# Hybrid block on one core: attention with a gated delta rule, new instruction order and compact merge masks

## What was changed

The places of all stages are new, so every engine's program order is. In the places of a unit, ScalarE's steps of `dots` (its table load by hand) now come at 60.39, before `gating`'s Exp and Ln at 66.55; before, the Exp and Ln stood at 72.22 and `dots`' step at 83.32. Both Tanh steps of `out_gate` come at 16.23 and 17.19; they were at 20.12 and 98.88. The bank `PROD` is laid out with its two matrices one behind the other (a, c, i in place of c, a, i), and the merge of a level copies only the columns whose odd half the level touches: 256 columns of 512, with masks of that size from a new tile `odd_masks`, loaded at the start. The counts of the waits for the small loads rise from 8 to 9, and the places of the later layers' early steps (`EARLY_AT`) are new; neither is shown.

```diff
 PLACES = [
-    (-1, [58.15, 102.35, 122.95, 127.22, 128.21, 137.79]),
-    (0, [14.26, 37.38, 42.45, 50.03, 54.27, 57.85]),
-    (0, [38.69, 42.88, 57.55, 60.32, 73.5, 108.98]),
-    (0, [74.71, 74.71, 79.64, 83.32, 95.03]),
-    (0, [22.53, 62.02, 72.22, 72.22, 82.18, 88.37, 184.62]),
-    (1, [20.12, 98.88]),
...
-    (2, [12.23, 32.92]),
-    (2, [20.71, 26.69]),
+    (-1, [56.41, 97.22, 130.64, 133.58, 133.62, 140.07]),
+    (0, [12.07, 38.73, 41.79, 50.0, 51.46, 52.53]),
+    (0, [40.91, 47.54, 51.47, 55.67, 78.98, 111.18]),
+    (0, [58.06, 58.06, 58.06, 60.39, 66.39]),
+    (0, [18.34, 56.19, 56.19, 66.55, 75.78, 76.96, 208.67]),
+    (1, [16.23, 17.19]),
...
+    (1, [75.98, 109.05]),
+    (2, [26.84, 32.58]),
...
+        odd_masks = sa("odd_masks", [P, NL, NC * SUBB // 2])
...
-        view = psum[PROD][:, :].rearrange("p (c a i) -> p c a i", c=NC, a=2)
+        view = psum[PROD][:, :].rearrange("p (a c i) -> p a c i", c=NC, a=2)
...
-                            o, r = psum[PROD][quad(w), c * CH:(c + 1) * CH], R[s][:, :, c, b, u * SUBB:(u + 1) * SUBB]
+                            o, r = view[quad(w), :, c, :], R[s][:, :, c, b, u * SUBB:(u + 1) * SUBB]
                             if half > 1:
-                                o = o.rearrange("p (a n two t) -> p a n two t", a=2, two=2, t=half)[:, :, :, 1, :]
-                                r = r.rearrange("p a (n two t) -> p a n two t", two=2, t=half)[:, :, :, 1, :]
-                            else:
-                                o = o.rearrange("p (a i) -> p a i", a=2)
+                                o, r = (t.rearrange("p a (n two t) -> p a n two t", two=2, t=half)[:, :, :, 1, :]
+                                        for t in (o, r))
...
-                    dve.copy_predicated(DG[s][:, N_PART:A_PART + 1, :, :], spread(mask(1 + li), 1, 2).bitcast(I32),
-                                        view.rearrange("p c a i -> p a c i")).then_inc(na_set.sem)
+                    kept, made = (t.rearrange("p a c i -> p a (c i)").rearrange(
+                        "p a (n two t) -> p a n two t", two=2, t=half)[:, :, :, 1, :]
+                        for t in (DG[s][:, N_PART:A_PART + 1, :, :], view))
+                    upper = odd_masks[:, li, :].rearrange("p (n t) -> p n t", t=half)
+                    dve.copy_predicated(kept, spread(upper, 1, 2).bitcast(I32), made).then_inc(na_set.sem)
...
-                    act.activation(BZ[quad(w), :, :], view[quad(w), :, 0, :], ACT.Copy)
+                    act.activation(BZ[quad(w), :, :], view[quad(w), 0, :, :], ACT.Copy)
```

More of the change, by code:

```diff
@@ L354, in att_tensor @@
             pe.wait_ge(*n_out.at(TILES - 1))
-            pe.wait_ge(small_loaded.sem, 8 * 16)
+            pe.wait_ge(small_loaded.sem, 9 * 16)
             for c in range(T // CH):
@@ L474, in products @@
                     for b in range(NB):
-                        m = pe.matmul(psum[PROD][quad(2 * b), c * CH:(c + 1) * CH], block(kL[s], c, b, 0),
+                        m = pe.matmul(view[quad(2 * b), :, c, :], block(kL[s], c, b, 0),
                                       R[s][:, :, c, b, SUBB:CH])
@@ L636, in att_vector @@
             dve.tensor_scalar(neg_a[:, :], neg_a[:, :], -1.0, None, MUL).then_inc(a_ready.sem)
-            dve.wait_ge(small_loaded.sem, 8 * 16)
+            dve.wait_ge(small_loaded.sem, 9 * 16)
             dve.tensor_scalar(norm_w[:, :], norm_w[:, :], 0.5, None, MUL).then_inc(nw_halved.sem)
@@ L887, in att_scalar @@
             turn = Turn(PROJ)
-            act.wait_ge(small_loaded.sem, 8 * 16)
+            act.wait_ge(small_loaded.sem, 9 * 16)
             act.activation(neg_a[:, :], neg_a[:, :], ACT.Exp).then_inc(a_exp.sem)
@@ L1010, in products @@
                 for w in (0, 2):
-                    act.activation(BZ[quad(w), :, :], view[quad(w), :, 0, :], ACT.Copy)
+                    act.activation(BZ[quad(w), :, :], view[quad(w), 0, :, :], ACT.Copy)
                 for w in (0, 2):
-                    m = act.activation(ATd[s][quad(w), :, quad(w + 1)], view[quad(w), :, 1, :], ACT.Copy)
+                    m = act.activation(ATd[s][quad(w), :, quad(w + 1)], view[quad(w), 1, :, :], ACT.Copy)
                 m.then_inc(at_set.sem)
@@ L1269, in att_sync @@
             sp.dma_start(eye[:, :], a["eye"]).then_inc(eye_loaded.sem, 16)
-            for t, name in ((wfa, "wfa"), (wga, "wga"), (wb, "wb"), (masks, "masks")):
+            for t, name in ((wfa, "wfa"), (wga, "wga"), (wb, "wb"), (masks, "masks"), (odd_masks, "odd_masks")):
                 sp.dma_start(t[:, :, :], a[name]).then_inc(small_loaded.sem, 16)
@@ L1380, in hybrid_block @@
         dt_first_in, dtu_first_in, up_loaded, down_loaded = eye_loaded, x_loaded, small_loaded, mamba_loaded
-        DT_FIRST, DTU_FIRST, UP_LOADED, DOWN_LOADED = 16 + QS * 16, 16 + QS * 16, 8 * 16 + 16, 10 * 16 + 16
+        DT_FIRST, DTU_FIRST, UP_LOADED, DOWN_LOADED = 16 + QS * 16, 16 + QS * 16, 9 * 16 + 16, 10 * 16 + 16
         dA_set, dBu_set, h_set = tally("dA_set"), rq_set.after(NG, 1), d_set.after(NG, 1)
@@ L2407 @@
     unit, upper = masks[0].astype(np.float32), [m.astype(np.float32) for m in masks[1:]]
+    odd = [np.tile(m[:, np.arange(SUBB) // h % 2 == 1], (1, NC)) for m, h in zip(upper, LEVELS)]
     masks += [unit - m for m in upper] + [1.0 - unit]
@@ L2412 @@
         "masks": np.stack(masks, axis=1).astype(np.float32),
+        "odd_masks": np.stack(odd, axis=1).astype(np.float32),
         "head_w": heads,
```

## The program it belongs to

```python
q = silu(conv4(x @ Wq)); k = silu(conv4(x @ Wk)); v = silu(conv4(x @ Wv))
g = exp(-softplus(x @ Wfa @ Wfb + dt_bias) * exp(A_log))     # a gate for each channel of k
beta = sigmoid(x @ Wb)
q, k = l2norm(q) * DK ** -0.5, l2norm(k)
def step(S, inp):                        # one token; S is (batch, head, dk, dv)
    qt, kt, vt, gt, bt = inp
    S = S * gt[..., None]
    delta = (vt - einsum('bhk,bhkv->bhv', kt, S)) * bt[..., None]
    S = S + kt[..., None] * delta[:, :, None, :]
    return S, einsum('bhk,bhkv->bhv', qt, S)
o = rmsnorm(o) * norm_w * sigmoid(x @ Wga @ Wgb)
x = x + o @ Wo
```

## Where the time went without the edit

| what | value |
|---|---|
| median of 3 runs | 2524.63 us (2520.38 to 2527.91) |
| the profiled execution | 2524.74 us, span 2522.9 us |
| PE busy | 2184.5 us (87%) |
| DVE busy | 1933.8 us (77%) |
| ACT busy | 1773.7 us (70%) |
| POOL busy | 1226.5 us (49%) |
| chain that ended last | PE 42%, ACT 22%, DVE 17%, issue 13%, POOL 5% |

### Its profile

How to read it: one execution, slowest core, us unless ns; L and a number is a source line. 1 busy time by engine, 2 the same in 40 slices (tenths; PEclk the granted TensorE clock), 3 DMA queues, 4 the chain that set the end, 5 groups by cost and what they waited for, 6 DMA issues and landing times.

```text
span 2522.9 us, 83070 instructions
## 1 busy us (share of the span) xinstructions
PE 2184.5 (87%) x36016; PEld 1269.6 (50%) x36016; DVE 1933.8 (77%) x3028; ACT 1773.7 (70%) x3625; POOL 1226.5 (49%) x1008
## 2 busy tenths in 40 slices
PE   6689999999999999999999899988768877888777
PEld 3356666666666666665565566666323322323223
DVE  3778888788778887888787787886358789898981
ACT  2678788778887787877787877775654757656522
POOL 0445544544355434544343344443056587867860
PEclk8799999999999999999999999998879999999989
DMA  1000000000000000000000000001063062434400
GB/s 58 23 10 13 13 14 24 13 13 14 24 13 14 13 13 24 19 19 19 19 20 19 20 29 13 13 6 28 6 192 67 31 142 56 117 67 107 111 13 9
DMA packets 49820, 90.81 MB, mean 36 GB/s; under 512 B 7980, under 2 KB 17964, under 8 KB 48944
## 3 DMA queue, kind: packets, MB, share of 16 engines
q1 hardware_dynamic: 49456, 85.50, 12.9%
HBM read 74.71 MB, written 10.76 MB: 34 GB/s over the span
## 4 chain that ended last, share of the span: by engine, by line
PE 42%; ACT 22%; DVE 17%; issue 13%; POOL 5%; SPq 1%; DMA 1%; POOLq 0%; DVEq 0%; ACTq 0%
PE bank L383 7%; DVE cv L669 4%; PE bank L620 4%; DVE bank L1852 3%; PE bank L595 2%; POOL dBu L2220 2%; PE pair L588 2%; ACT cen L1113 2%; PE bank L454 2%; PE bank L487 2%; ACT UM L1022 2%; PE pair L582 2%; PE pair L567 2%; PE bank L547 2%; PE pair L1518 1%
## 5 line engine op out<-in xcount | busy, mean ns | idle before, releaser
L669 DVE SCALAR_TENSOR_TENSOR cv<-raw,taps,cv 128x1024 f32<-128x1024 f32 x288 | 378.9, 1315 | 19.6 <-ACT cv L923 19.2
L383 PE MATMUL bank<-xn,W 128*128 128x512 f32 x768 | 370.3, 606 | 0.4 <-ACT gate L976 0.4
L1204 POOL TENSOR_TENSOR kq<-kq,tot 128x512 f32<-128x512 f32 x128 | 230.0, 1797 | 204.6 <-PE bank L454 204.6
L2220 POOL TENSOR_TENSOR dBu<-dtu_wide,Bn 128x1024 f32<-128x1024 f32 x128 | 301.6, 2373 | 45.1 <-DVE bank L1852 24.8
L1181 POOL TENSOR_TENSOR R<-kq,gate 128x1024 f32<-128x1024 f32 x32 | 77.4, 2418 | 500.4 <-PE bank L595 478.7
L2106 ACT ACTIVATE bank<-dt_wide,m_A 128x512 f32<-128x512 f32 x256 | 172.5, 687 | 110.7 <-DVE hc L1860 72.3
L383 PEld LDWEIGHTS bank<-xn,W 128*128 128x128 f32 x768 | 134.1, 194 | 104.7 <-issue 104.0
L588 PEld LDWEIGHTS pair<-vT,kT 64*128 64x128 f32 x1024 | 78.3, 187 | 166.4 <-ACT vT L1085 107.9
L922 ACT ACTIVATE raw<-bank 128x512 f32<-128x512 f32 x192 | 114.2, 595 | 64.1 <-PE bank L383 62.1
L588 PE MATMUL pair<-vT,kT 64*128 64x128 f32 x1024 | 128.0, 327 | 32.1 <-ACT vT L1085 32.1
L1206 POOL TENSOR_TENSOR R<-R,tot 128x512 f32<-128x512 f32 x128 | 155.1, 1212 | 0.0
(11 more groups left out here) (302 smaller groups left out, 5666.3 us busy)
## 6 DMA issues: line engine op xcount, KB each, us to landing
dt_wide<-ssm_wide SPq DMA_DIRECT2D x60, 256.0 KB, 4.9
dtu_wide<-ssm_wide SPq DMA_DIRECT2D x60, 256.0 KB, 7.7
W<-in_head_w SPq DMA_DIRECT2D x32, 448.0 KB, 4.2
WO<-in_out_w SPq DMA_DIRECT2D x32, 192.0 KB, 2.4
ssm_wide<-hfa SPq DMA_DIRECT2D x8, 512.0 KB, 2.8
ssm_wide<-vc SPq DMA_DIRECT2D x8, 512.0 KB, 2.9
Bn<-ssm_rows SPq DMA_DIRECT2D x64, 64.0 KB, 4.9
Cn<-ssm_rows SPq DMA_DIRECT2D x64, 64.0 KB, 3.5
```

The lines of the kernel that those rows point to most:

```text
L383: m = pe.matmul(psum[bank][:, :], w[:, (kind * KT + k) * P:(kind * KT + k + 1) * P], xn[:, k, b, cols], start=k == 0, stop=k == KT - 1)
L669: dve.scalar_tensor_tensor(cv[m % 2][:, :, :], raw[m % 2][:, :, i:i + SEG], taps[:, h, KQV[n], i:i + 1], cv[m % 2][:, :, :], MUL, ADD).the ...
L1204: pool.tensor_tensor(Lv[:, :, 0, :], Lv[:, :, 0, :], spread(two[:, :, 1], 2, half), MUL).then_inc(up_l.sem)
L2220: pool.tensor_tensor(dBu[at % AHEAD][:, :, :], dtu_wide[n % 2][:, half * DT2:(half + 1) * DT2, :], spread(Bn[sg][:, :], 1, DT2), MUL).then ...
```

## On the chip

Change in run time: -2.3%.

The changed kernel takes 2465.43 us (median of 4 runs, 2463.65 to 2466.74) against 2525.12 us before (4 runs): ratio 0.9765, 95% interval 0.9748 to 0.9782, a gain of 59.7 us. Most of it arises in the attention units.

The account below looks back on a forecast made before the run. No engine alone was taken to fill the time; TensorE, the fullest, left about 122 us idle. A little over half of the loads' 77 us plus some of the merge made 47 us: 2478 us, between 2440 and 2508.

Parts of the forecast that it names:

- the sum of 47 us: Whole kernel: a little over half of the loads' 77 us plus some of the merge's 47 us, giving 2478 us.
- No engine fills the time, and TensorE's idle share is what can be won.: Attention units: TensorE is fullest, 370.8 of 400 us; its idle 29.2 us, about 122 us over 1670, can be won.
- Gating's two automatic loads of 1.283 us vanish, 77 us of ScalarE.: ScalarE, gating's Exp and Ln: each one's automatic table load, 30 times, vanishes because dots' load now comes earlier.
- They lie on the chain with 2.5 us a unit, so a little over half of the 77 us comes back.: ScalarE's queue within a unit: both loads stand in the chain of waits, 1.28 and 1.25 us, while TensorE waits.
- The merge saves 0.3 us each, 47 us of VectorE, and counts for little.: VectorE, between levels of products: merge falls from 727 to 420 ns; TensorE has other work there, so little is counted.
- The order may make TensorE wait, 2560 us.: In-order queues: dots' steps, Tanh steps, k's transposes pushed together; TensorE waits 3.5 us in 32 units, 112 us; slower 0.10.

## Review

### Why the prediction was right, and where it was not

The prediction was 2478 us (2440 to 2508), faster; measured were 2465.4 us. The range held, but the way it was reached holds only in part. That the sum of 47 us came near the measured 59.7 is in part luck: it was made of the loads' length and some of the merge, while the order, which the prediction counted only as a risk, brought more than either. The main cause of the outcome is the new program order, the removal of the two loads included: with the old merge and the new order alone the kernel takes 0.9804 of the time before, 49.5 of the 59.7 us. It works mainly by taking ScalarE out of TensorE's way. TensorE's waits for ScalarE between 130 and 1650 us fall from 63.0 to 4.1 us in that run, while those for VectorE rise from 6.5 to 25.3; TensorE's busy time falls from 2184.5 to 2171.3 us, at a granted clock that is 1.00 instead of 0.99 in two of the four stretches between 130 and 1600 us.

- *No engine fills the time, and TensorE's idle share is what can be won.* Right: from 800 to 1200 us it was idle for 29.2 of 400 us before and for 23.7 after, at a granted clock of 1.00 in both. Not all of the gain is idle time, though: over the whole span its busy time fell by 12.7 us too, which the prediction did not count.
- *Gating's two automatic loads of 1.283 us vanish, 77 us of ScalarE.* Right: three loads a unit are left of five, and ScalarE is busy for 93 us less. The Trainium skill says the same as a rule (ScalarE: Activation LUTs, Table sets: the hidden batching unit): group functions by the set they share; it lists a set with both ln and exp. Here the trace agrees: behind one load by hand the Exp and Ln of gating run without another.
- *They lie on the chain with 2.5 us a unit, so a little over half of the 77 us comes back.* This is the step that failed. Removed alone, in the old order, the loads bring 14.6 us (ratio 0.9942). The chain showed how long the loads were, not how long TensorE stood still for them. In the very unit that the prediction read, TensorE did other stages' products for most of that time and waited 0.32 us for the copy behind the loads. All its waits for inverse's copies were 19.4 us and fell to 7.8. Its waits for the state's copies vT (22.5 us) and the scaled output (13.9 us) have other causes and remained. In the new order the same loads weigh quite differently: put back there, they cost 117 us: 71 us are TensorE's waiting for inverse's last copy, and 39 us are a longer busy time for the same matmuls, at a granted clock of 0.97 instead of 1.00 from 800 to 1200 us. In the new order TensorE comes to the product that reads this copy 1.2 us after the product before it, against 4 us in the old order (one unit of each). So the loads' removal is what the new order needs, and the order is what makes the removal pay; the two can't be priced one after the other.
- *The merge saves 0.3 us each, 47 us of VectorE, and counts for little.* The size was wrong, the weight right. It saves 0.18 us in the mean (727 to 550 ns), 27 us in all, since the first two levels stay at 0.72 us, and with the merge alone VectorE as a whole is busy for only 8 us less (1933.8 to 1926.0). Alone it is worth nothing (ratio 1.0024); on top of the new order it is worth some 10 us, not well fixed.
- *The order may make TensorE wait, 2560 us.* This did not come. It named both Tanh steps and the transposes of k as pushed together, but the first two places belong to the transposes of v, and the transposes of k moved apart. That the new order can lose is shown another way: with the two loads put back into it the kernel takes 2582.1 us, more than before, and TensorE then waits for inverse's last copy, which is none of the steps named.

Which moves of the order bring the rest is only partly settled. One is shown: with v's table load and Silu put ahead of the copies of kT and vT again, as before, the changed kernel loses 18 us. The opposite move, those two behind the copies, made alone in the old order with the two loads gone, also loses: 33 us against that kernel (1.0072 and 0.9942), as the wait goes on to the scaled output; with the output's transposes moved later as well it is still at 1.0026, with waits at gating's products in their place. So the remaining gain needs several places moved together; which ones is open.

### What to carry to other kernels

Price a removal by the wait of the engine that stands still for it, not by the length that it has on the chain: two loads with 77 us of length on ScalarE had only 19.4 us of TensorE's waiting behind them. Where several in-order queues are tight, a single move passes the wait to the next step in the same queue, so loads, places and the steps that read them have to be moved together, and a part may lose alone that gains in the whole. Try a part both ways, alone in the old kernel and undone in the new one: here the two loads were worth 14.6 us one way and 117 us the other.

### What the runs showed of the hardware that was not expected

The masked copy of 256 columns from the bank takes 0.72 us in runs of one or two words and 0.43 to 0.44 us in runs of four, eight or sixteen, at the same levels in the new order and in the old one; so at the first two levels halving the columns saves nothing. What in those forms is slow was not separated.

A table load costs 1.28 us and little besides: in the kernel with the loads put back, one starts at 1026.34 and the Exp behind it at 1027.64, right after a copy that ended at 1026.33. There the same table is loaded again. A load that changes the table looks alike; in the kernel before, at gating's Exp and Ln (start, us):

```profile
1044.38 1.06 ACT L981 ACTIVATE sq<-sq 128x1024 f32<-128x1024 f32 x1
1045.45 1.28 ACT L983 ACT_TABLE_LOAD   x1
1046.75 1.15 ACT L983 ACTIVATE sq<-sq,biases 128x1024 f32<-128x1024 f32 x1
```

The Trainium skill (ScalarE: Activation LUTs, What ACT_TABLE_LOAD costs) gives 1283 ns for the load, which agrees, and some 1380 ns of draining with every switch to a different set, which these lines do not show: from the Exp's end to the Ln's start pass 1.31 us. Here the measurement decides.
